# The order of work inside one step of the main stage of a graph layer with a quantised feed-forward: mask, counting, gathers and sample tiles move

### Which function is being tuned?

```python
edge_index = jnp.stack([src, dst])
x = x + _L0_gnn_ref(_layernorm(x, axis=-1), edge_index, L0_gnn_W, L0_gnn_b)
x = x + _L0_ffn_ref(_layernorm(x, axis=-1)[None], L0_ffn_ln_g, L0_ffn_ln_b, L0_ffn_w1, L0_ffn_w2)[0]

# graph layer: h = x @ W.T + b; degree-normalised sum over neighbours and the row itself
# feed-forward: every _qlinear(x, w) quantises its input with
amax = jnp.maximum(jnp.quantile(jnp.abs(x), 1.0 - 0.005), EPS)   # over the whole array
q = jnp.clip(jnp.round(x * 127 / amax), -128, 127) / (127 / amax)
wq = jnp.clip(jnp.round(w / gamma), -1.0, 1.0) * gamma           # ternary weights
# out = _qlinear(gelu(_qlinear(layernorm(x), w1)), w2)
```

### Which lines change?

In DVE's step, `keep` (mask, MAX8 and a small copy) moves from the end of the step to the place between the statistics of x1 and `y_low`. In ACT's step, |h| and the count of tile k-2 move ahead of the norm of tile k-1. In GpSimd's step, the gathers of the edges step move behind the norm's two passes. The four sample tiles' masks and counts are made one at the head of each of four turns of the loop (steps 8, 12, 16, 20) where they were one in each of steps 8 to 11.

```diff
--- before.py
+++ after.py
@@ -301,6 +301,8 @@
         pool.wait_ge(S["g_z_ready"], t.half + 1)
         after(pool, stacked[t.po], 64 * t.turn)
         nc.gpsimd.tensor_tensor(zglo[:, t.po, :], zg32, zghi[:, t.po, :], ALU.subtract).then_inc(S["g_low_ready"], 1)
+
+    def gather_ahead(pool, t):
         if t.plus(4).within(0, TILES):
             after(pool, S["g_low_ready"], t.plus(4).half - 1)
             gather(pool, t.plus(4))
@@ -441,6 +443,7 @@
                 gather(pool, Tile(0, 0), (s_tab, 16))
                 gather(pool, Tile(0, 2))
                 neighbours_low(pool, Tile(0, 0))
+                gather_ahead(pool, Tile(0, 0))
 
             @block.scalar
             def _(act):
@@ -797,14 +800,15 @@
                     between()
                 body(Tile(0, k))
             if late:
-                with eng.Fori(lo // 4, (lo + SAMPLE) // 4) as i:
+                with eng.Fori(lo // 4, lo // 4 + SAMPLE) as i:
                     if st:
                         st.enter(i, lo // 4, per + late_per)
+                    late(i)
                     for u in range(4):
-                        late(Tile(i, u))
+                        body(Tile(i, u), True)
                 if st:
-                    st.leave(SAMPLE // 4)
-                lo += SAMPLE
+                    st.leave(SAMPLE)
+                lo += 4 * SAMPLE
             with eng.Fori(lo // 4, hi // 4) as i:
                 if st:
                     st.enter(i, lo // 4, per)
@@ -869,6 +873,8 @@
                         nc.gpsimd.tensor_tensor(hs[:, b.slot, :], hs[:, b.slot, :], lng[:, :], ALU.mult).then_inc(S["h1_ready"], 1)
                         pool.wait_ge(S["h1_ready"], b.t + 1)
                         nc.gpsimd.tensor_tensor(hs[:, b.slot, :], hs[:, b.slot, :], lnb[:, :], ALU.add).then_inc(S["h2_ready"], 1)
+                    if e.odd == 0 and e.within(0, TILES):
+                        gather_ahead(pool, e)
 
                 steps_over(pool, step, -1, LO, 72, LAST + 1)
 
@@ -890,10 +896,6 @@
                         neighbours_z(act, e)
                     if b.within(0, TILES):
                         root(act, "e", "x1_stats_ready", "x1_std_ready", b, b.t + 1, 1.0 + EPS_LN, eps_xx)
-                        act.wait_ge(S["x1_coef_ready"], b.t + 1)
-                        after(act, h2_out[b.slot], 16 * b.turn)
-                        nc.scalar.activation(hs[:, b.slot, :], x1[:, b.odd, :], ACT.Identity, bias=cf["e"][:, b.slot, 1:2],
-                                             scale=cf["e"][:, b.slot, 0:1]).then_inc(S["h0_ready"], 1)
                     t = k.plus(-2)
                     if t.within(0, TILES):
                         sample = isinstance(t.i, int) and t.t < SAMPLE
@@ -905,12 +907,17 @@
                         if not isinstance(t.i, int) or t.t > SAMPLE:
                             act.wait_ge(S["abs_ready"], t.t + 1)
                             if late:
-                                before = 2 * k.t - (2 * LO - 3)
+                                before = 5 * k.i + (k.c + 1 + LO - 2 - SAMPLE - 5 * (LO // 4))
                             elif isinstance(t.i, int) and k.t < LO:
                                 before = t.t - SAMPLE
                             else:
                                 before = t.t
                             count(t, v, before)
+                    if b.within(0, TILES):
+                        act.wait_ge(S["x1_coef_ready"], b.t + 1)
+                        after(act, h2_out[b.slot], 16 * b.turn)
+                        nc.scalar.activation(hs[:, b.slot, :], x1[:, b.odd, :], ACT.Identity, bias=cf["e"][:, b.slot, 1:2],
+                                             scale=cf["e"][:, b.slot, 0:1]).then_inc(S["h0_ready"], 1)
 
                 def count(t, v, before):
 
@@ -924,10 +931,9 @@
                     act.wait_ge(S["abs_ready"], SAMPLE + 1)
                     count(Tile(0, SAMPLE), vs[:, SAMPLE % 2, :], 0)
 
-                def late(k):
-                    t = k.plus(-LO)
-                    count(t, vsam[:, bass.ds(t.t, 1), :].rearrange("p a d -> p (a d)"), 2 * k.t - (2 * LO - 2))
-                    step(k, True)
+                def late(i):
+                    t = Tile(i, -(LO // 4), 1)
+                    count(t, vsam[:, bass.ds(t.t, 1), :].rearrange("p a d -> p (a d)"), 5 * i + (LO - 2 - SAMPLE - 5 * (LO // 4)))
 
                 steps_over(act, step, -1, LO, HI, LAST + 3, between=catch_up, late=late)
 
@@ -992,7 +998,7 @@
                     return v.tensor_scalar(cand[0:rows, bass.ds(t.t * 8, 8)], top8[0:rows, t.slot, :], 1.0, None,
                                            ALU.mult, ALU.add, accum_out=neg[0:rows, 1:2])
 
-                def step(k):
+                def step(k, late=False):
                     t, b, f, e = k.plus(1), k.plus(-1), k.plus(2), k.plus(3)
                     edges = e.odd == 0 and e.within(0, TILES)
                     if f.within(0, TILES):
@@ -1012,6 +1018,14 @@
                     if b.within(0, TILES):
                         dve.wait_ge(S["x1_ready"], b.t + 1)
                         stats(st, "e", x1[:, b.odd, :], b.slot, "x1_stats_ready")
+                    a = k.plus(-3)
+                    if a.within(0, TILES):
+                        dve.wait_ge(S["abs_ready"], a.t + 1)
+                        if isinstance(a.i, int) and a.t < SAMPLE:
+                            v.max(sam[:, a.t * 16:a.t * 16 + 8], vsam[:, a.t, 0:512])
+                            v.max(sam[:, a.t * 16 + 8:a.t * 16 + 16], vsam[:, a.t, 512:1024]).then_inc(S["kept"], 1)
+                        else:
+                            keep(a, vs[:, a.odd, :]).then_inc(S["kept"], 1)
                     if t.within(0, TILES) and not (isinstance(k.i, int) and k.t == -1):
                         y_low(dve, t)
                     if b.within(0, TILES):
@@ -1020,14 +1034,6 @@
                         st.link(v.reciprocal(cf["e"][:, s, 0:1], std["e"][:, s:s + 1]))
                         v.tensor_scalar(cf["e"][:, s, 1:2], mv["e"][:, s, 0:1], cf["e"][:, s, 0:1], -1.0, ALU.mult, ALU.mult)\
                             .then_inc(S["x1_coef_ready"], 1)
-                    t = k.plus(-3)
-                    if t.within(0, TILES):
-                        dve.wait_ge(S["abs_ready"], t.t + 1)
-                        if isinstance(t.i, int) and t.t < SAMPLE:
-                            v.max(sam[:, t.t * 16:t.t * 16 + 8], vsam[:, t.t, 0:512])
-                            v.max(sam[:, t.t * 16 + 8:t.t * 16 + 16], vsam[:, t.t, 512:1024]).then_inc(S["kept"], 1)
-                        else:
-                            keep(t, vs[:, t.odd, :]).then_inc(S["kept"], 1)
 
                 def bracket():
 
@@ -1046,12 +1052,11 @@
 
 
                 per = (2 * 4 + 2) + 4 + 2 * 4 + 2 * 2 + 2 * 4
-                def late(k):
-                    step(k)
-                    t = k.plus(-LO)
+                def late(i):
+                    t = Tile(i, -(LO // 4), 1)
                     st.link(keep(t, vsam[:, bass.ds(t.t, 1), :].rearrange("p a d -> p (a d)")))
 
-                steps_over(dve, step, -1, LO, HI, LAST + 3, st=st, per=per, between=bracket, late=late, late_per=3 * 4)
+                steps_over(dve, step, -1, LO, HI, LAST + 3, st=st, per=per, between=bracket, late=late, late_per=3)
     mid.close()
 
 
```

### What does the profiler show before the change?

The page is one execution under the profiler, slowest core; times in us unless marked ns, Lnnn a source line. Parts: engine busy times, 40 slices in busy tenths (PEclk is TensorE's granted clock), DMA queues, the critical chain, the costliest instruction groups (busy, mean ns, idle before and its releaser), DMA issues. The chain is left out here.

```text
span 1379.4 us, 23962 instructions
## 1 busy us (share of the span) xinstructions
PE 1129.6 (82%) x6912; PEld 599.5 (43%) x6912; DVE 1197.9 (87%) x2517; ACT 737.9 (53%) x977; POOL 631.3 (46%) x402
## 2 busy tenths in 40 slices
PE   3599998999999999999999999999961488723222
PEld 3545554444454454445444444544431366510000
DVE  8778799898999999999998989999977599888887
ACT  7455564666566566656566666656641499700000
POOL 1245655565656566565656656565554123200000
PEclk8799999999999999999999999999985699955555
DMA  4345543655545464555545455554427999679999
GB/s 156 124 138 163 172 155 123 188 177 175 190 155 183 156 189 169 181 184 167 182 154 182 167 182 183 175 180 153 149 94 288 408 379 372 229 280 404 417 416 392
DMA packets 90375, 294.10 MB, mean 213 GB/s; under 512 B 13628, under 2 KB 13636, under 8 KB 90340
## 3 DMA queue, kind: packets, MB, share of 16 engines
q1 hardware_dynamic: 72036, 231.72, 48.3%
q10 hardware_dynamic: 11264, 40.97, 7.3%
q0 software_dynamic: 7040, 21.00, 4.9%
HBM read 149.74 MB, written 122.92 MB: 198 GB/s over the span
## 5 line engine op out<-in xcount | busy, mean ns | idle before, releaser
L947 PE MATMUL prod<-Whi,yhi 128*128 128x512 f16 x1264 | 377.1, 380 | 6.9 <-PEq L394 2.8
L947 PE MATMUL prod<-Whi,ylo 128*128 128x512 f16 x1264 | 376.9, 380 | 0.0
L947 PE MATMUL prod<-Wlo,yhi 128*128 128x512 f16 x1264 | 376.8, 380 | 0.0
L869 POOL TENSOR_TENSOR rows_b<-rows_b,lng 128x1024 f32<-128x1024 f32 x79 | 188.8, 2390 | 94.6 <-ACT rows_b L895 93.7
L303 POOL TENSOR_TENSOR rows_b<-rows_a,rows_b 128x1024 f16<-128x1024 f32 x40 | 85.3, 2131 | 255.6 <-ACT rows_b L291 248.8
L871 POOL TENSOR_TENSOR rows_b<-rows_b,lnb 128x1024 f32<-128x1024 f32 x79 | 188.6, 2388 | 6.2
L947 PEld LDWEIGHTS prod<-Wlo,yhi 128*128 128x128 f16 x1264 | 123.9, 98 | 149.9 <-issue 1.3
L947 PEld LDWEIGHTS prod<-Whi,ylo 128*128 128x128 f16 x1264 | 123.9, 98 | 149.7 <-issue 1.1
L947 PEld LDWEIGHTS prod<-Whi,yhi 128*128 128x128 f16 x1264 | 119.6, 98 | 145.7 <-issue 15.4
L989 DVE SCALAR_TENSOR_TENSOR mask<-rows_b,brk 128x1024 f32<-128x1024 f32 (+1 forms) x75 | 149.4, 1992 | 1.9 <-ACT rows_b L904 1.9
L281 ACT ACTIVATE rows_a<-rows_a,cf_x 128x1024 f32<-128x1024 f32 x79 | 97.9, 1240 | 89.3 <-DVE cf_x L242 89.3
(11 more groups left out here) (340 smaller groups left out, 1728.3 us busy)
## 6 DMA issues: line engine op xcount, KB each, us to landing
rows_a<-in_x SPq DMA_DIRECT2D x78, 512.0 KB, 4.5
x_rows<-x SPq DMA_DIRECT2D x78, 512.0 KB, 2.9
h_rows<-rows_b SPq DMA_DIRECT2D x78, 512.0 KB, 4.9
x_resident<-h_rows SPq DMA_DIRECT2D x78, 512.0 KB, 5.3
rows_a<-rows_b SPq DMA_DIRECT2D x160, 128.0 KB, 2.4
x_resident<-x_rows SPq DMA_DIRECT2D x40, 512.0 KB, 14.9
out_rows<-x_resident ACTq DMA_DIRECT2D x40, 512.0 KB, 5.5
o_x<-x_rows SPq DMA_DIRECT2D x38, 512.0 KB, 6.7
```

Of the source, the lines that this page charges most:

```text
L869: nc.gpsimd.tensor_tensor(hs[:, b.slot, :], hs[:, b.slot, :], lng[:, :], ALU.mult).then_inc(S["h1_ready"], 1)
L947: last = nc.tensor.matmul(prod[t.odd][:, hh], y[:, t.odd, dd], W[:, d, hh], start=(d == 0 and y is yhi and W is Whi), stop=(d == DC - 1 an ...
```

### How long did it take before?

| what | value |
|---|---|
| median of 3 executions | 1382.94 us (1381.51 to 1384.07) |
| the profiled execution: its time, its span | 1381.14 us, 1379.4 us |
| busy share: PE, DVE, ACT, POOL | 82%, 87%, 53%, 46% |
| PE's waits between 60 and 1090 us that end on ACT's scaled rows (L281) | 8.3 us in 17 |
| DVE's waits between 60 and 1090 us that end on PE's product (L1006) | 15.6 us in 7 |
| DVE's waits between 60 and 1090 us that end on ACT's root (L1020) | 16.4 us in 40 |
| one step near 600 us: `y_low` on DVE | 604.13 us, takes 1.20 us |
| the same step: first matmul of the multiply after the turn-over | 605.56 us, 0.37 us after PE's weight load went idle |

### Faster or slower?

New time over old: 0.9886, so faster.

The kernel took 1367.25 us (1363.71 to 1369.01, 4 runs) against 1382.26 us before in the same comparison: a ratio of 0.9886, 95% interval 0.9874 to 0.9898, 15.0 us less. The profiled execution took 1363.71 us, with a span of 1361.2 us. The last turn-over of the main stage starts at 983.3 us in it and at 1001.7 us in the one before, so the whole gain lies in the main stage.

A forecast was written before the change was run, and what follows sets the result against it. DVE was taken to set the pace, with TensorE the limit, or nearly, after the change. The new order's 16 us and the spread samples' 3 us make 19 us: 1364 us, between 1356 and 1375.

The forecast's parts named there:

- The main mechanism: DVE's edges step: the mask directly behind the statistics is over before GpSimd's subtraction begins, saving 1.55 us in two tiles.
- the new order of work: Main stage: TensorE becomes the limit, or nearly; 0.25 us a tile over about 65 tiles, 16 us.
- the spread of the sample masks: Held sample masks, spread over 16 tiles, fall partly into slack: 3 us back.
- The next limit: Main stage: TensorE becomes the limit, or nearly; DVE is 0.84 us behind it in two tiles (2 x 0.42).
- The 5.5 us: Between 205 and 230 us the held sample masks cost TensorE 29 matmuls (104 against 133), 5.5 us.
- GpSimd's order: GpSimd's step: the gathers behind the norm only keep the other chains short; no size given.
- The strongest rival: Norm some 3.5 us later, its GpSimd passes meet both masks: about 0.5 us more a tile, 1417 us; slower 0.05.
- masks that meet the bias pass: Other step: the mask may meet GpSimd's add of the bias, giving back about 1 us in two tiles.
- the freed 1.93: DVE's edges step: 1.55 us of mask wait and 0.38 us of root wait freed, in two tiles.

### Why was the prediction right, and where a step of it missed?

The forecast was 1364 us, between 1356 and 1375, faster; the measured time is 1367.25 us against 1382.26 before. The main mechanism is as forecast. That the total came out within 3 us is in part luck, since two terms missed to opposite sides: the new order of work was to give 16 us and the spread of the sample masks 3 more, while without the spread the kernel took 1361.67 us, 20.5 below the kernel before, and the spread then cost 5.6.

- **The main cause is as forecast: DVE set the pace, and its mask no longer waits for GpSimd's subtraction.** The mask of the edges step took 2.74 to 2.83 us beside the subtraction and takes 1.23 now; the mean of all masks between 430 and 930 us fell from 2.03 to 1.35 us, and two tiles from 24.0 to 23.4 us. That it is this overlap, and not the mask's place or the root, was shown by leaving most of the subtraction out of the kernel before, with every order as it was: 1359.5 us, and 45.1 us for four tiles on DVE instead of 48.1, while the wait for the root (8.1 us in 500) stayed.
- The Trainium skill, page "SBUF — State Buffer", section "Who interferes with whom", says that a DVE instruction with two SBUF inputs contends with a GpSimd instruction that reads SBUF. The same page, section "Summary: rules for kernel authors", adds that the second of the two to issue is fully blocked until the first has finished. The traces agree: the mask has |h| in SBUF as both of its inputs, and before, the one that started at 630.36 us under a subtraction that ended at 632.11 ended at 633.19, 1.08 us behind it, where a free mask takes 1.23 to 1.28 us in all. The sum of x1, with one input in PSUM, takes 1.27 us also where it runs beside a bias pass (607.71 us, in the kernel after).
- **The next limit was named rightly, and its distance misread.** The prediction took TensorE to be 0.42 us a tile below DVE, from a count of 193 matmuls in 35 us, and counted on 0.25 us a tile, 16 us. Over only three tiles such a count does not resolve this: by the starts of the turn-overs in the same stretch (95.74, 107.47 and 119.19 us) a tile took 11.73 us there, 0.30 us below DVE's 12.03, and after the change it takes just that (46.9 us for four). So the whole distance of 0.30 us was won, not a part of a larger one; over 65 tiles that is 19.5 us, near the 20.5 measured without the spread. From there on DVE has slack: with ACT's norm put back ahead of the counting, DVE waits 16.2 us in 500 for x's root, and the time is 1367.35 us, that of the kernel after.
- **The step that failed: the spread of the sample masks was to give 3 us back.** It costs time. With all of the change but the spread the kernel took 1361.7 us, 5.6 us less. The prediction let slack absorb a part of the work and took a held mask to cost the same wherever it stands. The slack is small: DVE needs 46.1 to 46.3 us for a plain turn of four tiles and TensorE 46.9, so a turn hides some 0.7 us of a held mask's 3.1. And the price is not the same: put together, the four masks lengthen one turn from 46.1 to 54.3 us, 8.2 us in all, where one in each of four turns costs 12.4. At equal prices the spread would have gained about 2 us (three more turns' slack, an estimate). Busy time is nearly the same in both; what differs is mostly DVE's idle time between instructions, and why it does was not isolated. The 5.5 us that the held masks were said to cost was read between 205 and 230 us, where TensorE's granted clock was 0.93; how much of it is the clock's was not separated.
- **The step that was under-read: GpSimd's order was said to keep other chains short only.** The gain depends on it. With the gathers put back ahead of the norm's passes the kernel took 1381.7 us, the time before: the passes then come later, the bias pass lies over the other step's mask (up to 2.96 us) and a pass of the norm over the compares (0.94 us each in the mean instead of 0.36).
- **The strongest rival was real, but not in this kernel.** The prediction named the norm's passes meeting the masks as the way to a slower kernel. With DVE's order changed alone, the other step's mask takes 2.46 us under the bias pass, and the kernel took 1399.1 us. In the change as a whole, where the gathers go behind, the mean of all masks is 1.35 us.
- **A term was missing: the two compares of the edges step.** After the change the gain pass stretches them from 0.73 to 1.16 us in two tiles. The prediction allowed 1 us in two tiles for masks that meet the bias pass, and DVE does need 23.1 us for two tiles after where 24.05 less the freed 1.93 and plus 1 gives 23.1. But only about 0.6 of it is the masks' and 0.4 is the compares', so the size of this allowance is right by luck. With DVE's move undone in the kernel after, the compares reach 1.77 us under the bias pass and the mask waits again: 1425.2 us, 43 us over before, of which the compares' 1.04 us over 39 pairs explains 41.

### What carries over to other kernels?

When two engines share a way to memory, list for the one that sets the pace every instruction that can be held, large or small, and lay the other engine's long instructions beside them in time; one overlap of 1.5 us in two tiles was worth the whole gain here, and each reordering that removes it can create the next one. So parts of a reordering are not judged alone: one part by itself was 17 us slower, leaving the same part out 58 us slower, together they gained 15. Before work is spread "into slack", compare the slack of one turn with what is added to it, and measure what the work costs in its new place: here a turn had 0.7 us of slack for 3.1 us of work, and the same work cost 2.1 us a piece where it stood together.

### What did the runs show of the hardware?

- The blocking goes both ways and by who is first: GpSimd's bias pass, behind a mask by 0.21 us, took 3.23 us instead of 2.35; a mask behind a pass by 0.48 us took 2.95 instead of 1.23.
- A short instruction can lose much more than its own length: two compares of 128 x 128 took 0.48 us with no GpSimd instruction beside them (in the run with the subtraction behind the passes), 0.65 us at the end of a bias pass (before), and 2.39 us when they started 0.23 us behind a gain pass (with the gathers ahead of the passes). The Trainium skill, page "SBUF — State Buffer", section "Who interferes with whom", lists `tensor_scalar` among the operations that can take the pair of ports shared with GpSimd; these rows agree.
- MAX8, with one input in SBUF, took 1.23 us in all of these traces, also where it ran wholly beside a bias pass.
- A queue in order passes a delay on to unrelated work: moving the subtraction behind the norm's two passes took it out of the mask's way and cost 111 us, since x's load stood behind the stacking in SyncE's queue.
